# Line attention: k^T v products of four lines in four column ranges of TensorE, turned back by two 128x128 transposes

### Which function is being tuned?

```python
def _lin_attn(x, wq, bq, wk, bk, wv, bv, wo, bo):
    b_, r_, c_, e_ = x.shape
    dv = e_ // H
    q = (x @ wq.T + bq).reshape(b_, r_, c_, H, DQK).swapaxes(2, 3)
    k = (x @ wk.T + bk).reshape(b_, r_, c_, H, DQK).swapaxes(2, 3)
    v = (x @ wv.T + bv).reshape(b_, r_, c_, H, dv).swapaxes(2, 3)
    q = jax.nn.elu(q) + 1.0
    k = jax.nn.elu(k) + 1.0
    q = q / q.mean(axis=3, keepdims=True)
    k = k / k.sum(axis=3, keepdims=True)
    ktv = jnp.einsum('brhcd,brhce->brhde', k, v)
    o = jnp.einsum('brhcd,brhde->brhce', q, ktv)
    ...
    return o @ wo.T + bo

h = xe + _lin_attn(_ln(xe, rn_g, rn_b), row_wq, ...)
hc = _ln(h.swapaxes(1, 2), cn_g, cn_b)
h = h + _lin_attn(hc, col_wq, ...).swapaxes(1, 2)
f = _ln(h, fn_g, fn_b)
f = jax.nn.gelu(f @ w1.T + b1, approximate=False) @ w2.T + b2
return jnp.moveaxis(h + f, -1, 1)
```

### What was edited?

Each of four lines now gets its own range of 32 output partitions, so its own range of 32 columns of TensorE, in place of its own range of PSUM columns. The stationary operand is widened from 8 to 32 columns (the k of the three next half lines stands in the other 24; what they give is not read), and the loops are exchanged, so that neighbouring matmuls write different ranges. ScalarE copies 128x128 in place of 8x512; two transposes of 128x128 replace eight of 8x128, and VectorE picks 8 of each 32 columns.

```diff
-    kr_sb = sb("kr", [P, 2, 16, 8])
+    kr_sb = sb("kr", [P, 2, 19, 8])
-    s8_sb = sb("s8", [8, 2, TILE])
+    s_sb = sb("s", [P, 2, P])
...
-    ps_sum, ps_st, ps_v = ps_turn[:, 0:P], ps_turn[:, 0:64], ps_turn[:, 0:64]
+    ps_sum, ps_st, ps_v = ps_turn[:, 0:P], ps_turn[:, 0:2 * P], ps_turn[:, 0:64]
...
-                    for l in range(LINES):
-                        last = pe.transpose(ps_st[:, 8 * l:8 * l + 8], s8_sb[:, l // 4, P * (l % 4):P * (l % 4) + P],
-                                            w("ident", slice(0, 8))[:, 0:8])
+                    for half in range(2):
+                        last = pe.transpose(ps_st[:, P * half:P * half + P], s_sb[:, half, :], w("ident"))
...
-                    for l in range(4):
-                        for h in range(2):
+                    for h in range(2):
+                        for l in range(4):
                             n = 8 * j + 2 * l + h
-                            last = pe.matmul(ps_s[0:8, P * l:P * l + P], kr_sb[:, u % 2, n, :], ct_sb[:, u % NC, n, 0:P],
-                                             start=(h == 0), stop=(h == 1))
+                            last = pe.matmul(ps_s[32 * l:32 * l + 32, 0:P],
+                                             kr_sb[:, u % 2, n:n + 4, :].rearrange("p n c -> p (n c)"),
+                                             ct_sb[:, u % NC, n, 0:P], start=(h == 0), stop=(h == 1))
...
-                    act.activation(s8_sb[:, j, :], ps_s[0:8, :], ACT.Copy).then_inc(s_Sc, 1)
+                    act.activation(s_sb[:, j, :], ps_s[:, 0:P], ACT.Copy).then_inc(s_Sc, 1)
...
+            dve.memset(kr_sb[:, :, 16:19, :], 0.0)
...
-                    dve.tensor_tensor(split(kr_sb[:, u % 2, :, :]), split(kq_sb[:, u % 2, :, 0:8]),
+                    dve.tensor_tensor(split(kr_sb[:, u % 2, 0:16, :]), split(kq_sb[:, u % 2, :, 0:8]),
...
-                    dve.tensor_copy(st_sb[:, :, :], ps_st.rearrange("p (l c) -> p l c", c=8)).then_inc(s_STc, 1)
+                    dve.tensor_copy(st_sb[:, :, :], ps_st.rearrange("p (l c) -> p l c", c=32)[:, :, 0:8]).then_inc(s_STc, 1)
```

### What did one profiled run look like?

The page is one execution under the profiler, slowest core; times in us unless marked ns, Lnnn a source line. Parts: engine busy times, 40 slices in busy tenths (PEclk is TensorE's granted clock), DMA queues, the critical chain, the costliest instruction groups (busy, mean ns, idle before and its releaser), DMA issues. The chain is left out here.

```text
span 11068.6 us, 167308 instructions
## 1 busy us (share of the span) xinstructions
PE 10325.9 (93%) x57564; PEld 7042.7 (64%) x57564; DVE 7937.7 (72%) x10976; ACT 5548.0 (50%) x9047; POOL 3710.7 (34%) x3206
## 2 busy tenths in 40 slices
PE   8989998999998999999999999997999899888888
PEld 3339994346665666666666666665888788734444
DVE  7771215874442777777777777777888788889999
ACT  6770003667775444444444444443555455566776
POOL 5660000258885000000000000001333566578887
PEclk9999999999998999999999999998999999999999
DMA  5553233589998777777777777773443333277776
GB/s 168 171 160 80 76 78 103 160 219 308 310 314 276 209 212 210 210 213 213 208 212 213 211 210 210 212 209 117 142 149 138 122 138 138 117 194 202 201 200 187
DMA packets 1329065, 2052.62 MB, mean 185 GB/s; under 512 B 92144, under 2 KB 1068400, under 8 KB 1274736
## 3 DMA queue, kind: packets, MB, share of 16 engines
q1 hardware_dynamic: 1328240, 2041.93, 63.8%
HBM read 1194.79 MB, written 779.67 MB: 178 GB/s over the span
## 5 line engine op out<-in xcount | busy, mean ns | idle before, releaser
L1597 DVE SCALAR_TENSOR_TENSOR conv_ffn()_acc<-conv_ffn()_t,all_w,conv_ffn()_acc 128x1024 f32<-128x1024 f32 x2048 | 2509.7, 1276 | 125.4 <-ACT conv_ffn()_acc L1537 125.4
L1461 PE MATMUL psum<-conv_ffn()_win,conv_ffn()_bands 120*96 120x256 f32 (+1 forms) x10496 | 2493.7, 385 | 0.0
L1461 PEld LDWEIGHTS psum<-conv_ffn()_win,conv_ffn()_bands 120*96 120x96 f32 (+1 forms) x10496 | 1703.7, 167 | 805.7 <-issue 367.0
L1941 POOL TENSOR_TENSOR line_attention(row,)_sq<-line_attention(row,)_ct 128x512 f32<-128x512 f32 x256 | 265.9, 1039 | 4737.2 <-ACT line_attention(row,)_ct L1881 4736.3
L648 PE MATMUL psum<-conv_qk,gram()_g 128*128 128x128 f32 x6144 | 756.0, 280 | 10.4 <-DMA gram()_g<-scratch_glob 10.4
L2301 POOL TENSOR_TENSOR ffn()_lo<-ffn()_z,ffn()_stack 64x512 fp32r<-64x512 f32 x512 | 677.9, 1324 | 250.0 <-POOL ffn()_xlo L2293 204.6
L648 PEld LDWEIGHTS psum<-conv_qk,gram()_g 128*128 128x128 f32 x6144 | 707.4, 192 | 29.2 <-DMA gram()_g<-scratch_glob 12.0
L1546 ACT ACTIVATE conv_ffn()_made<-psum 96x512 f32<-96x512 f32 (+1 forms) x576 | 342.5, 595 | 734.4 <-PE psum L1461 733.6
L676 DVE COPY gram()_qk<-psum 128x512 f32<-128x512 f32 x256 | 176.9, 691 | 722.2 <-PE psum L648 722.2
L1029 POOL TENSOR_TENSOR local_branch(True,)_y<-local_branch(True,)_xg,local_branch(True,)_r 128x512 f32<-128x512 f32 x128 | 162.4, 1268 | 1401.7 <-DVE local_branch(True,)_r L998 1401.7
L1472 PE MATMUL psum<-all_w,conv_ffn()_h 128*128 128x64 f32 x4096 | 519.0, 282 | 116.8 <-DVE conv_ffn()_h L1607 113.6
(11 more groups left out here) (316 smaller groups left out, 23046.2 us busy)
## 6 DMA issues: line engine op xcount, KB each, us to landing
scratch_t<-conv_ffn()_wide SPq DMA_DIRECT2D x256, 520.0 KB, 5.7
conv_ffn()_other<-scratch_d SPq DMA_DIRECT2D x128, 1024.0 KB, 11.7
conv_ffn()_zx<-scratch_z SPq DMA_DIRECT2D x256, 325.0 KB, 6.3
conv_ffn()_win<-scratch_t SPq DMA_DIRECT2D x640, 121.9 KB
conv_ffn()_win<-scratch_t SPq DMA_DIRECT2D x576, 128.0 KB
scratch_z<-project_out()_z SPq DMA_DIRECT2D x128, 520.0 KB, 6.4
conv_ffn()_zy<-scratch_z SPq DMA_DIRECT2D x128, 520.0 KB, 8.6
gram()_g<-scratch_glob SPq DMA_DIRECT2D x256, 258.0 KB, 3.9
```

What stands on the lines that cost most here:

```text
L1461: last = pe.matmul(ps_toe[p % 2][0:size, W * j:W * j + W], bands_sb[0:count * rows, at + size * dx:at + size * dx + size], win_sb[0:count ...
L1597: dve.scalar_tensor_tensor(acc, window(s, o, t), w("dw3")[:, t:t + 1], acc, ALU.mult, ALU.add).then_inc(s_tap, 1)
```

### How fast was the old version?

| | |
|---|---|
| time, median of 3 runs | 11060.07 us (11054.78 to 11075.61) |
| profiled execution, its own time | 11070.48 us |
| its span in the profile | 11068.6 us |
| TensorE matmul busy (PE) | 10325.9 us, 93% |
| TensorE weight load busy (PEld) | 7042.7 us, 64% |
| VectorE busy (DVE) | 7937.7 us, 72% |
| ScalarE busy (ACT) | 5548.0 us, 50% |
| GpSimd busy (POOL) | 3710.7 us, 34% |
| granted TensorE clock, mean | 0.98 of full speed |

### What happened to the run time?

The edit saved 1.5% of the run time.

The changed kernel takes 10902.26 us (median of 4 runs, 10895.27 to 10909.07) beside 11067.84 us for the kernel before in 4 runs (11054.78 to 11094.92). The ratio is 0.9847, 95% interval 0.9827 to 0.9868: 165.6 us less. The profiled execution took 10909.07 us, its span is 10906.9 us.

What follows compares the result with a forecast made beforehand. TensorE was taken to bound the rows, TensorE and VectorE in turn the columns. Savings of 1.3 us per row unit and 0.8 us per column unit, times 64 each, gave 83 + 52 = 135 us: 10925 us, range 10870 to 11000 us.

Steps and rivals of the forecast that it cites:

- What bounds the stages: Row attention: TensorE, busy 382.6 of 400 us; column attention: TensorE and VectorE, each busy 90%, waiting for each other in turn.
- The overlap: k^T v groups, two per unit: matmuls in different column ranges overlap, so each shrinks from 1.91 us to 0.7 to 1.25 us.
- The upper bound: k^T v group: 1.25 us if issue and weight loads, 0.07 to 0.08 us per small transpose, set the pace.
- The transposes: Transposes of each unit: two full ones take about 0.33 us, in place of 0.66 us.
- TensorE's whole saving: Row and column attention: TensorE loses 1.6 to 2.7 us per unit, from groups and transposes together.
- Not all is gained, as VectorE becomes the limit: Row and column units: VectorE's remaining work limits the gain to 1.3 us per row unit, 0.8 us per column unit.
- the ends of the sum: Expected unit lengths: 13.4 us in rows (1.3 saved), 14.7 us in columns (0.8 saved), 64 units each.
- VectorE's work stays: VectorE's work per unit was taken as unchanged: 12.7 us in a row unit, 13.9 us in a column unit.
- What stood beside that work: Short waits of VectorE for ScalarE and TensorE, expected to remain in each row and column unit beside VectorE's work.
- The way to a slower kernel: k^T v matmuls: no overlap at 128 columns, dearer loads; about 35 us more, 11095 us; slower by over 0.2%: chance 0.03.

### Why was the prediction right, and where its sizes were off?

The main cause of the 165.6 us: the k^T v matmuls of four lines, each in its own range of 32 columns of TensorE, run at the same time. Sixteen instructions took 0.65 us in place of 1.91 us, twice per unit, 128 units in all; with the same 32-column operand in a single range they still took 1.91 us and the kernel took as long as before (11098.02 us beside 11093.26 us, ratio 1.0002). The two stages became 180.1 us shorter by the two profiles.

- What bounds the stages: the prediction named TensorE for the rows, and both engines in turn for the columns. For the rows it was right: TensorE was busy for 96%, and with 0.70 us per unit taken from VectorE's reciprocal the kernel before did not change (ratio 1.0000). For the columns it was not refuted: that cut gave nothing there either (976.0 us in both), but TensorE waited 1.19 us at another place for VectorE's later steps, and of 0.37 us per unit taken from TensorE's transposes only 0.16 us came back. How much of VectorE's work counted there is open.
- The overlap: it was read from matmuls in four ranges in the last stage, eight of 512 moving columns each in 1.07 us, and expected to carry over to 128 columns with a group of 0.7 to 1.25 us. It came out at 0.65 us, just below the lower end. The upper bound, an issue pace of 0.07 to 0.08 us taken from the small transposes, was wrong: four instructions started in each 0.1 us. What the Trainium skill says in "TensorE: Matmul & The Clock Gate", Part 3, that small matmuls packed into tiles of the array run concurrently, this trace bears out: 16 instructions in 0.65 us, of 0.27 us each.
- The transposes: 0.33 us expected, 0.38 us measured. Cutting the eight small ones to two in the kernel before gave only about 19 us in the two stages, so the turn is a side effect.
- TensorE's whole saving: 1.6 to 2.7 us per unit expected. By the busy times, 14.1 us per row unit became 11.2 us (339.11 of 400 us, in which 763 VectorE instructions at 25.1 per unit make 30.4 units), so 2.9 us, a little more than expected. The unit became shorter by 1.55 us only; the rest became TensorE's waits, 2.0 us in place of 0.6 us in a row unit.
- Not all is gained, as VectorE becomes the limit: right, and shown. With the reciprocal cut by 0.70 us the changed kernel took 10825.27 us: undisturbed units became 0.70 us shorter, its row stage 33.6 us and its column stage 36.0 us. With half of the k^T v matmuls left out of the changed kernel, a third of a group's time, it took 10930.31 us (ratio 0.9878), and an undisturbed unit took as long as in the changed kernel.
- The terms that were mis-sized are the ends of the sum, 13.4 us for a row unit and 14.7 us for a column unit. They measured 13.15 us and about 14.25 us, so 1.55 and 1.25 us saved in place of 1.3 and 0.8, or about 180 us in place of 135 us. The step that failed is that VectorE's work stays: by its busy time it fell from 12.7 to 12.0 us per row unit and from 14.0 (13.9 in the prediction) to 13.6 us per column unit, though its instructions are the same. The likely reason is when they run beside GpSimd's, which the last section tells. What stood beside that work, 0.7 us expected per row unit and 0.8 us per column unit, came out at about 1.15 and 0.75 us (the mean column unit of that stretch, 14.37 us, less 13.6), so in the rows it was underestimated and hid part of the error.
- The measured time, 10902 us, lies 23 us below the predicted 10925 us, inside the range of 10870 to 11000 us. That it is so near is in part luck: the stages gained 45 us more than expected, but the median before turned out 8 us higher than the 11060 us it was taken from, and the time fell by 14 us less than the two stages did. The way to a slower kernel, no overlap at 128 columns and dearer loads, did not come: loads of 32 columns took 110 ns in place of 90 ns and were hidden even without overlap, as the run with the wide operand in one range shows.

### What carries over to other kernels?

If several small matmuls have a stationary operand of at most 32 columns and their outputs can stand in different ranges of 32 partitions, put them there, and pad the operand if need be: padding cost nothing here (load 110 ns in place of 90 ns, ratio 1.0002), and the order of the loops did not matter (0.67 us for a group in place of 0.65 us). Before counting on the gain, find what sets the pace next: take a little work from the second engine, as two engines that are both busy for 90% look alike in the profile. Such a cut tests only the stretch of the chain in which it lies. The saving stops where the second engine sets the pace, and then the next microsecond has to come from that engine (here VectorE's reciprocal, on which TensorE waits through the shared PSUM bank).

### What did the hardware show that was not expected?

Several of VectorE's small instructions between SBUF buffers took two to four times as long where GpSimd worked in the same moment, so their times went with the phase of the two engines. In the kernel before, DVE and POOL in row attention:

```profile
8005.71 1.11 DVE L2060 SCALAR_TENSOR_TENSOR line_attention(row,)_g<-line_attention(row,)_g,line_attention(row,)_vb,line_attention(row,)_inv 128x64 f32<-128x64 f32 x1
8006.85 0.85 DVE L2067 TENSOR_TENSOR line_attention(row,)_gm<-line_attention(row,)_g,all_w 128x64 f32<-128x64 f32 x3
```

```profile
8005.70 1.04 POOL L1941 TENSOR_TENSOR line_attention(row,)_sq<-line_attention(row,)_ct 128x512 f32<-128x512 f32 x1 [2.28 <-ACT line_attention(row,)_ct L1881]
```

and in the kernel after:

```profile
8003.44 0.27 DVE L2061 SCALAR_TENSOR_TENSOR line_attention(row,)_g<-line_attention(row,)_g,line_attention(row,)_vb,line_attention(row,)_inv 128x64 f32<-128x64 f32 x1
8003.75 1.80 DVE L2068 TENSOR_TENSOR line_attention(row,)_gm<-line_attention(row,)_g,all_w 128x64 f32<-128x64 f32 x3
```

```profile
8003.69 1.04 POOL L1941 TENSOR_TENSOR line_attention(row,)_sq<-line_attention(row,)_ct 128x512 f32<-128x512 f32 x1 [2.79 <-ACT line_attention(row,)_ct L1881]
```

The same small operation took 1.11 us where GpSimd's squares started with it and 0.27 us where it came just before them; the one behind it paid then. In the row stretch the changed kernel's means moved from 549 to 281 ns for `q`'s low part, from 597 to 223 ns for the minimum and from 1106 to 275 ns for `g`, and from 335 to 651 ns (times three) for the masked weights: about 0.5 us less per unit in sum, most of the 0.7 us that VectorE's busy time fell. The phase does not need the column ranges: with two of the eight transposes in the kernel before, `g` took 0.28 us and the masked weights 1.80 us as well, in a unit of 14.45 us. The Trainium skill, "SBUF — State Buffer", section "SBUF: two separate sides", says that GpSimd and certain VectorE instructions, among them those with two inputs in SBUF, share a pair of ports, and that the one that comes first keeps it for its whole instruction. The traces agree with that (`g` 1.11 us behind squares that started 0.01 us earlier, 0.27 us ahead of them), but no run here moved GpSimd's work alone.

TensorE's clock can fall in the middle of a busy stage. With half of each sum left out, TensorE waited 1.75 us for VectorE's reciprocal instead of about 1.27 us in the columns, and the eight matmuls that turn the lines ran behind it at a granted clock of 0.50, 2.13 us in place of 1.15 us. The wait alone does not decide it: row units of that run have the same wait of 1.51 us with and without a drop behind it. Less TensorE work so ended in a kernel slower by 0.3% than the changed one, while its undisturbed units were as long.
